# Another order of the first weight pairs, block sums moved, and a last row tile in halves, in an attention and gated-MLP kernel on eight cores

## What was changed

Gate/up takes the first three weight pairs (not two) with column groups 0 and 1, and then the same three with groups 2 and 3. GpSimd forms the weight sums of pair 2 (before: VectorE) ahead of its sums of y for groups 2 and 3, and the load of pair 2 is issued ahead of the sums of pair 1. The parity of the weight buffers behind pair 2 is turned round, which moves three tiles of the down weights and two of `xd`. VectorE forms all five sums of h for block 1 behind block 0 (before: two of them within block 0). The last row tile is normalised in two halves, one on ScalarE and one on VectorE, and each half is stored by itself.

```diff
-ITS = ([(hp, tp) for tp0 in (0, 2) for hp in (0, 1) for tp in (tp0, tp0 + 1)]
-       + [(hp, tp) for hp in range(2, NHP) for tp in range(NTP)])
+ITS = ([(0, 0), (0, 1), (1, 0), (1, 1), (2, 0), (2, 1), (0, 2), (0, 3), (1, 2), (1, 3), (2, 2), (2, 3)]
+       + [(hp, tp) for hp in range(3, NHP) for tp in range(NTP)])
...
-    wd21 = wd_comp("wd21", (74, 14, 18))
-    wds0 = wd_comp("wds0", (22, 182, 186))
+    wd21 = wd_comp("wd21", (74, 28, 32))
+    wds0 = wd_comp("wds0", (36, 182, 186))
...
-    xd = [at(f"xd{i}", o * KB, [P, D], F32) for i, o in enumerate((2, 6, 28, 32))]
+    xd = [at(f"xd{i}", o * KB, [P, D], F32) for i, o in enumerate((2, 6, 14, 18))]
...
     def w_buf(hp):
-        return 2 if hp == 2 else hp % 2
+        return hp if hp < 3 else (hp + 1) % 2
...
             def w_ready(n):
-                if tp == 0 and hp < 2:
+                if tp == 0 and hp < 3:
                     e.wait_ge(pool_w, 5 * hp + n)
                 elif tp == 0:
-                    e.wait_ge(dve_w, 5 * (hp - 2) + n)
+                    e.wait_ge(dve_w, 5 * (hp - 3) + n)
...
-                e.activation(r[:], r[:], AF.Identity, bias=shift[:, v % 2:v % 2 + 1],
+                w = 512 if v == NU - 1 else D
+                e.activation(r[:, 0:w], r[:, 0:w], AF.Identity, bias=shift[:, v % 2:v % 2 + 1],
                              scale=rstd[:, v % 2:v % 2 + 1]).then_inc(act_nrm, 1)
...
             hp, tp = divmod(it, NTP)
-            if 1 <= hp <= NHP - 2 and tp >= 1:
+            if 2 <= hp <= NHP - 2 and tp >= 1:
                 for op in ((0, 1), (2, 3), (4,))[tp - 1]:
                     w_sum(hp + 1, op)
...
-            if blk + 1 < NBLK:
+            if 1 <= blk < NBLK - 1:
                 h_sums(blk + 1, (0, 1))
...
             if blk + 1 < NBLK:
-                h_sums(blk + 1, (2, 3, 4))
+                h_sums(blk + 1, (2, 3, 4) if blk else range(5))
...
+            if v == NU - 1:
+                r = xd[v % 4]
+                e.wait_ge(dve_shift, v + 1)
+                e.tensor_scalar(r[:, 512:D], r[:, 512:D], rstd[:, sl:sl + 1], shift[:, sl:sl + 1],
+                                ALU.mult, ALU.add).then_inc(dve_last, 1)
...
+        e.wait_ge(pe_att, NU)
+        load_w(2)
         for op in range(5):
             w_sum(1, op)
-        e.wait_ge(pe_att, NU)
-        load_w(2)
+        for op in range(5):
+            w_sum(2, op)
         y_sums(2)
         y_sums(3)
         for hp in range(3, NHP):
-            last = max(it for it in range(NIT) if ITS[it][0] == hp - 2)
+            prev = hp - 3 if hp < 5 else hp - 2
+            last = max(it for it in range(NIT) if ITS[it][0] == prev)
             e.wait_ge(pe_gu, (last + 1) * G_MM)
             load_w(hp)
+            if hp == 4:
+                e.wait_ge(pe_gu, 12 * G_MM)
...
         def store_out(v):
+            w = D
+            if v == NU - 1:
+                w = 512
+                e.wait_ge(dve_last, 1)
+                e.dma_start(out=out_d.ap()[v // NT, (v % NT) * P:(v % NT + 1) * P, w:D],
+                            in_=xd[v % 4][:, w:D]).then_inc(o_last, 16)
             e.wait_ge(act_nrm, v + 1)
-            e.dma_start(out=out_d.ap()[v // NT, (v % NT) * P:(v % NT + 1) * P, :],
-                        in_=xd[v % 4][:]).then_inc(o_out[v % 4], 16)
+            e.dma_start(out=out_d.ap()[v // NT, (v % NT) * P:(v % NT + 1) * P, 0:w],
+                        in_=xd[v % 4][:, 0:w]).then_inc(o_out[v % 4], 16)
...
+        e.wait_ge(o_last, 16)
```

More of the change, by code:

```diff
@@ L168, in build_program @@
     o_out = [sem(f"o_out{i}") for i in range(4)]
+    o_last = sem("o_last")
     pe_wp = sem("pe_wp")
@@ L200, in build_program @@
     dve_shift = sem("dve_shift")
+    dve_last = sem("dve_last")
     pool_ve = sem("pool_ve")
```

## The computation

```python
# x: (16, 2048, 1024) float32; layernorm has no weights
q = x @ Wq;  k = x @ Wk;  v = x @ Wv
attn = softmax(causal(q @ k.T) / 32)
y = layernorm(x + (attn @ v) @ Wo)
wg, wu, wd = w_gate / 127, w_up / 127, w_down / 127   # int32 in -127..127
gate = y @ wg.T;  up = y @ wu.T                       # hidden size 3072
out = layernorm(y + (silu(gate) * up) @ wd.T)
```

## Baseline

| what | value |
|---|---|
| time, median of 3 runs | 1417.56 us (1416.55 to 1425.14) |
| profiled execution: its own time | 1420.64 us |
| profiled execution: span of the slowest core (core 7) | 1419.1 us |
| spans of cores 0 to 6 | 1416.4, 1414.0, 1409.7, 1415.3, 1409.2, 1415.7, 1409.8 us |
| TensorE (PE) busy, core 7 | 1391.0 us, 98% of the span |
| VectorE (DVE) / ScalarE (ACT) / GpSimd (POOL) busy | 825.3 / 355.8 / 154.8 us |
| one GpSimd sum of y, 128x2048 bf16 | 4.08 us (five for a `tp`) |
| one GpSimd sum of weights, 128x1024 bf16 | 2.12 us (five for an `hp`) |
| gate/up in the chain that ended last | 511.75 us for 2356 matmuls |
| PE's wait for DVE at L688, core by core: 0, 2, 3, 4, 5 | 5.5, 1.9, 4.6, 1.8, 4.6 us |
| PE's wait for POOL at L769, core by core: 0, 2, 3, 4, 5 | none, none, 0.6, none, none |

### Profiler output for the unedited kernel

One profiled execution on the slowest core, in us unless ns is written; L12 is line 12 of the kernel. 1 busy time (PEld: TensorE's weight loads), 2 busy tenths in 40 slices (PEclk: granted clock), 3 DMA queues, 4 the chain that ended last, 5 costly groups with the idle time before them and its releaser, 6 DMA issues.

```text
span 1419.1 us, 19846 instructions; the slowest of 8 cores (1409.2 to 1419.1 us)
## 1 busy us (share of the span) xinstructions
PE 1391.0 (98%) x6528; PEld 635.1 (45%) x6528; DVE 825.3 (58%) x1304; ACT 355.8 (25%) x579; POOL 154.8 (11%) x214
## 2 busy tenths in 40 slices
PE   6999999999999999899999999999999999999997
PEld 2444444444444444344444444444444444444443
DVE  0104333323443456577787778777776677777775
ACT  1133222222222113233322222223332121111111
POOL 5001101011101239600000000000000000000000
PEclk9999999999999999999999999999999999999999
DMA  9946844568865969312343554454246955555551
GB/s 142 165 97 130 178 108 112 116 116 167 195 137 114 174 133 129 107 47 71 82 132 105 149 123 119 123 142 115 62 147 198 292 204 199 197 200 198 199 200 74
DMA packets 144179, 202.10 MB, mean 142 GB/s; under 512 B 74960, under 2 KB 110288, under 8 KB 141008
## 3 DMA queue, kind: packets, MB, share of 16 engines
q1 hardware_dynamic: 126800, 145.77, 34.9%
q0 software_dynamic: 17280, 55.06, 22.5%
HBM read 141.03 MB, written 78.12 MB: 154 GB/s over the span
## 4 chain that ended last, share of the span: by engine, by line
PE 90%; DMA 3%; SPq 3%; POOL 2%; DVE 1%; issue 0%; ACT 0%; DVEq 0%; POOLq 0%; ACTq 0%
PE PS L321 36%; PE PS L394 19%; PE PS L275 8%; PE PS L249 8%; PE PS L259 8%; PE PS L295 7%; PE PS L234 4%; SPq L848 3%; DMA hb<-hdram 1%; DMA wk<-wkt 1%; DMA rb<-ybf 1%; DMA hdram<-hst 0%; POOL ys L765 0%; POOL rb L769 0%; POOL ra L768 0%
## 5 line engine op out<-in xcount | busy, mean ns | idle before, releaser
L555 DVE TENSOR_REDUCE nmax<-PS 128x1 f32<-128x128 f32 (+15 forms) x32 | 41.3, 1291 | 177.7 <-PE PS L275 177.7
L275 PE MATMUL PS<-xT,qT 128*128 128x512 bf16 (+3 forms) x640 | 124.7, 347 | 0.0
L295 PE MATMUL PS<-v,ET 128*128 128x512 bf16 x544 | 122.3, 379 | 0.0
L249 PE MATMUL PS<-xT,A 128*128 128x512 bf16 x512 | 115.1, 379 | 1.1 <-DVE B L505 1.1
L259 PE MATMUL PS<-B,xT 128*128 128x512 bf16 x512 | 115.7, 379 | 0.0
L321 PE MATMUL PS<-rb,wa 128*128 128x512 bf16 x384 | 100.3, 384 | 3.9 <-POOL rb L769 3.9
L321 PE MATMUL PS<-ra,wb 128*128 128x512 bf16 x384 | 99.6, 382 | 0.0
L321 PE MATMUL PS<-ys,wa 128*128 128x512 bf16 x384 | 98.5, 379 | 0.5 <-DVE hst L593 0.5
L321 PE MATMUL PS<-ra,ws 128*128 128x512 bf16 x384 | 98.5, 379 | 0.2 <-DVE tmp L579 0.2
L321 PE MATMUL PS<-rb,ws 128*128 128x512 bf16 x384 | 98.5, 379 | 0.0
L321 PE MATMUL PS<-ys,wb 128*128 128x512 bf16 x384 | 98.5, 379 | 0.0
(11 more groups left out here) (118 smaller groups left out, 1762.3 us busy)
## 6 DMA issues: line engine op xcount, KB each, us to landing
hdram<-hst SPq DMA_DIRECT2D x48, 512.0 KB, 3.3
hb<-hdram SPq DMA_DIRECT2D x16, 1536.0 KB, 7.2
xr<-x SPq DMA_DIRECT2D x32, 512.0 KB, 4.1
ydram<-xr SPq DMA_DIRECT2D x32, 512.0 KB, 3.0
xd<-ydram SPq DMA_DIRECT2D x32, 512.0 KB, 7.6
out<-xd SPq DMA_DIRECT2D x32, 512.0 KB, 3.0
wdx<-wst POOLq DMA_DIRECT2D x12, 896.0 KB, 4.1
xT<-xt POOLq DMA_DIRECT2D x8, 1024.0 KB, 30.5
```

The source lines that it names most:

```text
L249: mm = e.matmul(bank(4 + (n + 1) % 2), A[:, dc, m * P:(m + 1) * P], xT[G % NXT][:, dc, :], start=dc == 0, stop=dc == ND - 1)
L275: mm = e.matmul(bank(c, w), q[:, dc, j * P:(j + 1) * P], xT[(4 * s + c) % NXT][:, dc, 0:w], start=dc == 0, stop=dc == ND - 1)
L295: mm = e.matmul(bank(b0 + h), ET[u % NE][:, k, :], V[(s * NT + k) % NV][:, h * 512:(h + 1) * 512], start=k == 0, stop=k == t)
L555: e.reduce_max(nmax[:, u % 4:u % 4 + 1], PS[:, 0:(u % NT + 1) * P], axis=AX.X, negate=True).then_inc(dve_nmax, 1)
```

## Measured

The kernel needs nearly the same time, 0.41% less.

The kernel with the change took 1413.74 us in the median of 22 runs (1409.59 to 1574.78); the kernel before, timed beside it, took 1419.29 us (1416.03 to 1705.51). The ratio is 0.9959, with a 95% interval of 0.9941 to 0.9977: 0.4% faster, clear of noise. On the 1417.56 us that the forecast started from, the ratio makes 1411.7 us.

What follows compares the result with a forecast made beforehand. TensorE bounds the kernel, busy 98% of core 7's span: 1419.1 - 6.7 - 4.2 - 0.5 = 1407.7 us there. With 1.5 us above the slowest span, about 1408.5 us; 8 times in 10 between 1403.5 and 1413.5 us.

Steps and rivals of the forecast that it cites:

- the new order of the first weight pairs: Before column group 3 in gate/up, core 7's 3.9 us wait for GpSimd's last y sum goes: about 6.7 us with clock.
- the moved block sums: In the first down block, TensorE's 2.5 us wait behind VectorE and 1.7 us of low clock go on core 7.
- the halved last tile: At the kernel's tail, halving the last tile saves perhaps 0.5 us.
- the low clock behind its two pauses: Core 7: clock 0.53 before column group 3 loses about 2.8 us; 0.83 in the first down block costs 1.7 us.
- The cores came where they were put: Spans after the change: core 7 at 1407.7 us, cores 0, 3 and 5 at 1407 or 1408 us.
- The step that failed: An execution's own time lies 1.5 us above its slowest span, which makes about 1408.5 us.
- The late sums just fit: Behind the first down block, five sums take about 4.5 us; the first is wanted 5.2 us after the block's end.
- The way to the other side: Pair 2's earlier load crowds transposed reads of y; block 1 starves, two pauses of about 6 us each, ending at 1421 us.

## Looking back

### Why the prediction was right in its direction and range, and what came was two thirds of it

The forecast went from 1417.56 to 1408.5 us. On the slowest core it counted 6.7 us for the new order of the first weight pairs, 4.2 us for the moved block sums and 0.5 us for the halved last tile. The measured ratio of 0.9959 makes 1411.7 us.

**The main cause.** Before, VectorE took up two sums of block 1's h in the middle of the first down block, and that h had not landed; VectorE stood, and TensorE, which needed an eviction behind these sums, stood 1.8 to 5.5 us on seven cores of the profile and 0.9 us on the eighth. The waits of cores 1 and 6, which the page before does not give:

```profile
PE PS L394 <- DVE xd L688: 4.8, 1, 4.8
PE PS L394 <- DVE xd L688: 0.9, 1, 0.9
```

Moving these two sums behind the block takes the stall away. With this edit alone the median core fell from 1412.95 to 1408.3 us; with the whole change it is 1408.0 us, so this edit is 4.65 of 4.95 us. The load itself is not faster: on core 7 the h of block 1 landed 14.0 us after its issue before, and 15.4 us with the change. It now lands at 1123.2 us, 8.4 us before VectorE comes to it.

**The clock behind a pause.** The forecast counted the low clock behind its two pauses at 2.8 and 1.7 us, some seven tenths of each pause. That held in kind. In the kernel before, the 24 matmuls behind the wait in the down block took 8.02 us on core 0 and 6.81 us on core 7, where 24 take 5.34 us at a granted clock of 1.00: about 2.7 and 1.5 us lost (core 0, then core 7; start, us, instruction):

```profile
1128.36 8.02 PE L394 MATMUL PS<-wds,hb 128*128 128x512 bf16 x24 [5.53 <-DVE xd L688]
1132.51 6.81 PE L394 MATMUL PS<-wds,hb 128*128 128x512 bf16 x24 [2.47 <-DVE xd L688]
```

In the first 3.24 us behind core 0's wait the granted clock is 0.50, the lower of the clock's two levels, 1.2 GHz against 2.4 GHz; from 1135 us on it is 1.00 again, and with the change it is 1.00 all along there. The Trainium skill ("TensorE: Matmul & The Clock Gate", Part 1: The HAM clock gate) says that idling brings TensorE back to the lower one and that it has to be busy for a while to leave it. The trace agrees with both, in the 0.50 behind the wait and the 1.00 after more work. But not every pause has this price: behind the waits of 1.9 and 1.8 us on cores 2 and 4 of the kernel before, the clock is 1.00.

**The cores came where they were put.** The forecast had core 7 at 1407.7 us and cores 0, 3 and 5 at 1407 or 1408 us. In the profiled execution after, they took 1407.7, 1407.6, 1407.7 and 1411.0 us; the last had a stray wait (one that a core has in some executions only) of 3.2 us in attention. That core 7 came out to the tenth is partly luck: the moved sums gave it 3.3 us and not 4.2 us (2.5 us of wait and 1.5 us of clock, less the 0.7 us of wait that is left), and its waits for wk at the start of the kernel, outside the change, were 11.2 us in place of 12.1 us.

**The step that failed: the time was made from the typical core.** The forecast added 1.5 us to a span of about 1407 us. The 1.5 us are right, but the time is that of the slowest of eight cores, and in 11 of 20 executions at least one core still stood over 1411 us. Where none did, the time came to 1409.6 to 1411.7 us. Before, 143 of 200 cores stood over 1411 us anyway; that stray waits were partly hidden among them, and show now that the common wait is gone, is read from this spread and was not tested by itself. The lowest time fell by 6.4 us (1416.03 to 1409.59), while over all executions the gain is 0.4%, or 5.8 us of 1417.56 us, where 9 us were forecast.

**The term that was mis-sized: the new order.** 6.7 us were put on the reordered first weight pairs, from one wait of 3.9 us for GpSimd's last y sum and the low clock behind it. That wait stood on core 7 of one execution, whose 1420.64 us was above the median of 1417.56 us; on cores 3 and 5 it was 0.6 and 1.1 us (the profile puts the latter on VectorE), and on the other five there was none. The mechanism was right: before, the sum was ready 0.25 to 1.1 us before its product began on every core, so that a little lateness makes a wait, and with the whole change 10.5 to 16.0 us before. The size was not: with the new order alone, no profiled core waited for GpSimd, and the ratio was 0.9994 (0.9971 to 1.0017), nothing that can be measured. What the new order is worth shows only with the common wait gone: with the moved sums alone, the two cores that still waited for GpSimd (2.5 and 1.8 us) were the slowest of the profile, at 1410.7 us against 1408.1 to 1408.4 us for the other six. A core with late reads of y can still pay elsewhere: with the transposes of E issued first on top of the whole change, one core's h stores stood behind those reads in SyncE's program, and TensorE lost 7.0 us there.

**The late sums just fit, nearly.** The forecast had the first sum of block 1 ready when its product wants it. It was, by 0.15 us on core 7 (ready at 1132.57, read at 1132.72 us). It overlooked what stands behind the five sums: two sums of block 2 and the evictions of block 1, for one of which TensorE waits 0.66 us. That costs 0.7 to 0.8 us on every core, also where h used to be in time: the fastest single core was at 1406.6 us before and at 1407.6 us with the moved sums alone. The way to the other side that the forecast named, reads of y crowded by the earlier load of pair 2 and a block 1 that starves, at about 6 us each, did not come: no core of the profile after waits for a sum of y, and the late sums cost these 0.7 to 0.8 us.

**The halved last tile.** 0.5 us were forecast. From the start of ScalarE's last pass to the end of the span it is 4.25 us before (1414.85 to 1419.1) and 3.7 us after (1408.72 to 1412.4): 0.55 us. The other cores agree, with 4.24 to 4.45 us before, 4.24 to 4.32 us with the moved sums alone and 3.68 to 3.87 us after. It was not timed by itself.

**What stays open.** Apart from the waits for GpSimd, the stray waits were seen at two places: transposes of E behind a load of x that waits for a slow store of y (3.0, 3.2 and 3.9 us on three profiled cores), and h stores behind late reads of y (1.7, 2.9 and 7.0 us with the transposes of E first, 1.8 us with the new order alone). Both are waits in SyncE's program. Issuing the transposes of E first did not narrow the spread (15 of 80 cores over 1411 us against 14 of 160); issuing two h stores earlier left 2 of 56. Whether the second explains most of the stray time is not settled. Why a store of y takes 13 us on one core and 6 us on another was not tried; on both, a load of xT that GpSimd issued 0.6 us behind the store was under way (17.4 us to its landing on the first, 14.7 us on the second).

### What to carry to other kernels

When the time is that of the slowest of several cores, read the wait on every core before pricing it: one found on most cores is worth its length and any low clock behind it, one found on few cores may be worth nothing until the waits that most cores have are gone. In an engine's program, put work that waits for a load behind work that others wait for, and then follow that program to its next handover, since the moved work pushes something else back. When a wait common to most cores goes, expect the rare ones to set the time. Where a wait is put on an engine whose result the program does not need at that point, look for the one that it does need and ended just before.

### What the runs showed that was not expected

One long transfer can delay TensorE through a chain of programs that has no arithmetic in it: a store of y landed 13.3 us after its issue, SyncE held a load of x for it, and the transposes behind that load came so late that TensorE stood 3.0 us, some 24 us after the store was issued.

The length of a pause between matmuls alone did not decide whether a low clock followed. Pauses of 0.66, 1.8 and 1.9 us left the granted clock at 1.00, and those of 3.9 us and more were all followed by 0.50; between these it went either way: 0.54 over the 3 us behind a pause of 2.1 us (new order alone, core 4), but 1.00 behind pauses of 3.1 us (new order alone, core 6) and 3.2 us (whole change, core 5).

GpSimd's sum of y, 128x2048 in bf16, took 4.08 us, and VectorE's sum of the same shape 1.22 us, 3.3 times less. The Trainium skill ("GPSIMD Engine Reference", 3.1 Elementwise — side-by-side cycle accounting) gives 1.96 times for an add in float32; for bf16 the measurement decides.
